# A four-layer graph network: start registers loaded per fourteen pairs, and distinct rows in empty edge slots

## The chip, the core and the metric

One core of one Trainium2 chip runs the whole program. Its engines are TensorE (PE; PEld is its weight load), VectorE (DVE), ScalarE (ACT), GpSimd (POOL) and SyncE (SP), each with a sequencer of its own (DVEq is VectorE's), and 16 DMA engines move the data. The metric is the device time of one execution in microseconds (us); the median of several executions is compared.

## The reference, cut to what matters

The network has 50,000 nodes of 64 features and 50,000 edges, sorted by destination. Each of four layers normalises the node rows, sends them along the edges, sums them at the far end, transforms the sums and adds the result to `x`:

```python
h = jnp.maximum(_layernorm(x, axis=-1), 0.0)
...
out = jax.ops.segment_sum(msg, col, num_segments=n) + b     # L0, L1, L3: by destination
...
edge_in = jnp.concatenate([h[row], h[col], radial], axis=1) # L2: a two-layer MLP on every edge
e = jax.nn.silu(edge_in @ We1 + be1)
e = jax.nn.silu(e @ We2 + be2)
...
agg = jax.ops.segment_sum(e, row, num_segments=h.shape[0])  # L2: by source
```

Destinations come as sorted data; sources are uniformly random.

## The kernel before, in words

**Set-up.** Edges are loaded, degrees are counted by matmuls, and for every column of 128 edges the start of the four-tile window that holds its destinations is written as a word offset into `window_start`. For the edge order of L2, `edges_by_src` in DRAM has 128 x 592 slots of one 16-byte record: the row of the edge's far node, its key within its bucket, and its radial term in three parts. SP first fills all slots with -1 from the tile `minus` (line 471). POOL later scatters the 50,000 real records over them (line 606), so that each bucket of 256 source nodes begins at a whole column of 128 slots. The other 25,776 slots stay as they were filled.

**Node stages.** Between the edge loops the nodes pass in 28 chunks. They are not touched here.

**Destination loops of L0, L1, L3.** 196 pairs of columns per layer. ScalarE copies a pair's row numbers and keys (lines 794 and 795), POOL gathers the pair's 2 x 128 rows with two indirect DMAs (line 616), VectorE makes one-hot matrices (line 1196; in L0 also a bucket one-hot, line 1204) and splits the rows in three bfloat16 parts (lines 1213 and 1216), TensorE multiplies them (line 1505), and VectorE adds the two window sums to `aggregate` at a column that stands in a register (line 1227). Row buffers form a ring of seven pairs: ScalarE writes pair q's row numbers when pair q-7 has been summed.

VectorE's program for this is `turn_of` (line 1229). One turn covers seven pairs; turns 1 to 26 are the body of a hardware loop. A turn begins with one instruction (line 1232) by which VectorE's sequencer loads fourteen starts from `window_start` into registers. Then, for each pair s, it makes the one-hots and splits the rows of pair s+1 and folds pair s.

**Source loop of L2.** 148 quads of columns. For quad q, ScalarE's `sorted_rows` (lines 813 to 815) turns the records to row numbers, with Relu, so that an empty slot's -1 becomes row 0; POOL gathers four times 128 rows of `table_b` (line 625); VectorE adds them to TensorE's expanded sum (line 1285, `pre`); ScalarE's silu, attention and more follow. ScalarE's order in step s is: row numbers of quad s, then work on quads s-2 and s, then the silu of quad s-1, then the attention of s-2. So row numbers of quad s come after the silu of quad s-2, which needs that quad's gathered rows. An empty slot's key is -1, so its one-hot is all zero and nothing that was gathered for it reaches a sum. VectorE and SP load sixteen bucket starts per four quads (lines 1313 and 492).

Of the kernel before, what the change touches and what calls it, by code (L numbers as in the profile page):

```python
# [34 lines left out]
D = 64  # L35
C = 392
# [8 lines left out]
PAIRS = C // 2  # L45
RING = 7
CHUNK = 14
CHUNKS = C // CHUNK
# [77 lines left out]
def gnn_kernel(nc, x, src, dst, edge_attr, W0, b0, prelu_a, W1, b1, We1, be1, We2, be2, Wa, ba,  # L126
# [12 lines left out]
    with ExitStack() as ctx:  # L139
# [3 lines left out]
        def sem(name):  # L143
            return ctx.enter_context(nc.semaphore(name))
# [75 lines left out]
        bias_raw, bias_rest, bias_low = (part(BIAS_WIDE)[0:3, :] for _ in range(3))  # L220
        minus = part(SLOTS)
        wr_raw, wr_rest, wr_low = (part(D)[0:RAD, :] for _ in range(3))
# [83 lines left out]
        bias_split, rest_made, rows_split = sem("bias_split"), sem("rest_made"), sem("rows_split")  # L306
        zero_ready, filled = sem("zero_ready"), sem("filled")
        signed, counts_made, counts_summed, bucket_step, buckets_flipped, group_hot, ranked, placed = (
# [131 lines left out]
        def _(sp):  # L440
# [27 lines left out]
            sp.dma_start(xs_by_tile[:, NODE_TILES + 1, :], zero[:, 0:D]).then_inc(x_copied, 16)  # L468
            by_src_rows = by_src.rearrange("(p t) d -> p (t d)", p=P)
            for k in range(4):  # L470
                sp.dma_start(by_src_rows[:, k * SLOTS:(k + 1) * SLOTS], minus).then_inc(filled, 16)
            sp.wait_ge(x_copied, X_COPIES)
# [101 lines left out]
        def _(pool):  # L574
            nc.gpsimd.iota(tmpi[0], [[1, WP]], base=0, channel_multiplier=0)
            nc.gpsimd.iota(e_int[0][:, 0:1], [[0, 1]], base=0, channel_multiplier=1)
            nc.gpsimd.iota(e_int[0][:, 1:2], [[0, 1]], base=DUMP, channel_multiplier=1)
            nc.gpsimd.iota(row_of_i, [[-3, 4]], base=0, channel_multiplier=1)
            nc.gpsimd.memset(epsc[:, :], EPS)
# [83 lines left out]
        def _(act):  # L663
# [49 lines left out]
            for n in range(5):  # L713
# [93 lines left out]
                def sorted_rows(q, slot, turn):  # L807
                    four = bass.ds(4 * q, 4)
                    by_slot = smeta.rearrange("p (t d) -> p t d", d=4)
                    halves = smeta.bitcast(BF16).rearrange("p (t d) -> p t d", d=8)  # L810
                    if not (isinstance(q, int) and q < RQ):
                        act.wait_ge(pre_made, q - RQ + 1)
                    nc.scalar.activation(q_int[slot], by_slot[:, four, 0], ACT.Relu)
                    nc.scalar.copy(q_key[slot], by_slot[:, four, 1])
                    nc.scalar.copy(q_rad[slot][:, 0:9 * RQ].rearrange("p (w a k) -> p w a k", w=3, k=3),
                                   halves[:, four, 4:7].unsqueeze(1).to_broadcast([P, 3, 4, 3])).then_inc(rows_ready, 1)
# [47 lines left out]
        def _(dve):  # L864
# [9 lines left out]
            nc.vector.memset(ones[:, :], 1.0)  # L874
            nc.vector.memset(minus, -1.0)
            nc.vector.memset(zero[:, :], 0.0).then_inc(zero_ready, 1)
# [8 lines left out]
            link = linker(dve, setup_step, 0)  # L885
            dve.wait_ge(iota_done, 1)
            link(nc.vector.tensor_copy(colf, tmpi[0][:, 0:P]))
            link(nc.vector.tensor_copy(col16[:, :], tmpi[0]))
# [197 lines left out]
            for n in range(5):  # L1086
# [132 lines left out]
                def fold(q, slot, starts, l=l):  # L1219

                    g = KEYED[l] * PAIRS + q
                    dve.wait_ge(window_summed, g + 1)
                    for j in range(2):
                        if not (isinstance(g, int) and 2 * g + j == 0):
                            dve.wait_ge(folded, 2 * g + j)
                        at = agg[:, bass.ds(starts[2 * slot + j], WD)]
                        nc.vector.tensor_tensor(at, at, p_win[third[slot]][:, j * WD:(j + 1) * WD],  # L1227
                                                ALU.add).then_inc(folded, 1)

                def turn_of(t, final=False, l=l):  # L1230

                    starts = nc.values_load_multi_w_load_instructions(  # L1232
                        window[0:1, bass.ds(t * (2 * RING), 2 * RING)], engines=(mybir.EngineType.DVE,), min_val=0,
                        max_val=(C - WIN) * D,
                        skip_runtime_bounds_check_because="the set-up keeps every start within 0..(C - WIN) * D")[1]
                    for s in range(RING):
                        if not (final and s == RING - 1):
                            if l == L0:
                                bucket_hots(t * RING + s + 1, (s + 1) % RING)
                            window_one_hots(t * RING + s + 1, (s + 1) % RING)  # L1240
                            split_rows(t * RING + s + 1, (s + 1) % RING, t + (s + 1) // RING)
                        fold(t * RING + s, s, starts)

# [100 lines left out]
                turn_of(0)  # L1344
                with dve.Fori(1, PAIRS // RING - 1) as t:
                    turn_of(t)
                turn_of(PAIRS // RING - 1, final=True)
                dve.wait_ge(folded, 2 * PAIRS * (KEYED[l] + 1))
# [291 lines left out]
```

## Time and profile before

| | us |
|---|---|
| median of 3 executions | 3769.08 (3768.91 to 3770.70) |
| profiled execution, its own time | 3777.21 |
| its span, first to last instruction | 3775.4 |
| L0, L1, L3 destination loops, by POOL's gathers | about 561, 496, 495 |
| L2 source loop, by POOL's gathers | about 847 |

A row of a profile gives times in us unless marked ns; busy time is that of an engine, and "issue" as the end of an idle time means that no wait on another engine ended it. TensorE's granted clock (PEclk) is a share of 2.4 GHz; its two levels are 1.2 and 2.4 GHz, so a mean between 0.5 and 1 is a mixture.

### The profile page before, as it was taken

Reading aid. Unit: us, or ns where it says so; the run is one execution under the profiler, and the core shown is the slowest. Engines: PE = TensorE matmul, PEld = TensorE weight load, DVE = VectorE, ACT = ScalarE, POOL = GpSimd, SP = SyncE. Lnnn points to the kernel's source line nnn. Section 1 sums busy time; section 2 is a strip of 40 time slices with the busy share of each in tenths; the row PEclk is TensorE's granted clock in tenths of the full one; section 3 lists DMA queues with packets and bytes.
Section 4 is the critical chain, followed back from the end, with each engine's and each line's share of the span. In section 5 each row is a group of like instructions: output and inputs, shape, how many; then the busy total and the mean of one; then the engine's idle time right before and its main releaser. Section 6 shows DMA issues by size and latency. Waiting matters only on the chain.

```text
span 3775.4 us, 97854 instructions
## 1 busy us (share of the span) xinstructions
PE 2442.8 (65%) x29666; PEld 1921.1 (51%) x29666; DVE 2805.8 (74%) x7157; ACT 1425.6 (38%) x4474; POOL 2311.7 (61%) x2254
## 2 busy tenths in 40 slices
PE   5770166666566355555777577878777896555559
PEld 3440055555455245555555466666665554554547
DVE  8988878878799677777788366666654597777776
ACT  6992233333333111110677355555543342111102
POOL 0000166766577777777778677676654597777770
PEclk9995588888765555555899799898887897555559
DMA  6004311111145211111577444444468685111119
GB/s 163 0 0 146 131 23 23 24 23 23 31 157 164 84 26 26 26 26 26 195 262 257 127 100 98 95 102 95 95 80 69 124 279 167 26 26 26 26 25 272
DMA packets 320077, 346.36 MB, mean 92 GB/s; under 512 B 160381, under 2 KB 237328, under 8 KB 319888
## 3 DMA queue, kind: packets, MB, share of 16 engines
q1 hardware_dynamic: 248610, 286.43, 24.3%
q0 software_dynamic: 69120, 58.87, 12.7%
q8 instruction: 29, 0.48, 0.1%
q10 hardware_dynamic: 2286, 0.31, 0.1%
q14 instruction: 32, 0.26, 0.0%
HBM read 208.52 MB, written 149.69 MB: 95 GB/s over the span
## 4 chain that ended last, share of the span: by engine, by line
issue 24%; POOL 22%; DVE 20%; PE 18%; ACT 6%; DMA 5%; DVEq 5%; ACTq 1%; POOLq 0%; SPq 0%
POOL edges_by_src L606 12%; POOL arena L616 8%; DMA arena<-table,arena 4%; DVE arena L1196 3%; ACT arena L700 3%; DVE aggregate L1227 3%; DVEq L1232 3%; PE psum L1563 2%; PE psum L1597 2%; PE psum L1586 2%; DVE arena L1204 2%; PE psum L1579 2%; PE psum L1505 2%; POOL arena L625 2%; DVE arena L1213 2%
## 5 line engine op out<-in xcount | busy, mean ns | idle before, releaser
L616 POOL DMA_INDIRECT arena<-table,arena x1176 | 1133.8, 964 | 868.4 <-ACT arena L795 545.9
L1505 PE MATMUL psum<-arena 128*128 128x64 bf16 x14112 | 772.9, 229 | 529.7 <-DVE arena L1216 529.4
L1505 PEld LDWEIGHTS psum<-arena 128*128 128x128 bf16 x14112 | 687.2, 122 | 636.5 <-issue 521.1
L625 POOL DMA_INDIRECT arena<-table_b,arena x592 | 563.5, 952 | 291.5 <-issue 168.0
L1227 DVE TENSOR_TENSOR aggregate<-aggregate,psum 128x256 f32 x1176 | 491.3, 418 | 80.2 <-PE psum L1505 2.5
L606 POOL DMA_INDIRECT edges_by_src<-meta,position x392 | 452.2, 1153 | 147.8 <-issue 127.2
L1196 DVE TENSOR_SCALAR arena<-col,arena 128x512 bf16<-128x512 f16 x1176 | 378.5, 364 | 141.3 <-issue 95.9
L794 ACT COPY arena<-src_row 128x2 int32 (+1 forms) x588 | 112.0, 190 | 892.8 <-PE psum L1505 876.4
L802 ACT ACTIVATE arena<-psum,minus_big 128x196 bf16<-128x196 f32 x392 | 162.5, 419 | 350.8 <-PE psum L1534 350.8
L1532 PE MATMUL psum<-base_digit,select 98*128 98x196 f16 x784 | 147.5, 289 | 146.3 <-DVE arena L1204 145.7
L1213 DVE TENSOR_TENSOR arena<-arena 128x128 f32<-128x128 f32 x588 | 172.6, 294 | 87.9 <-DMA arena<-table,arena 87.5
L700 ACT ACTIVATE arena<-arena 128x393 f16<-128x393 f16 x392 | 223.1, 618 | 12.7 <-PE psum L1370 2.0
L1324 DVE TENSOR_TENSOR aggregate<-aggregate,psum 128x128 f32 x592 | 169.3, 286 | 58.5 <-PE psum L1597 0.2
L1285 DVE TENSOR_TENSOR arena<-psum,arena 128x256 f32<-128x256 f32 x148 | 62.6, 423 | 186.1 <-DMA arena<-table_b,arena 182.7
L1438 PEld LDWEIGHTS psum<-bd_W,arena 128*128 128x128 f32 x1176 | 178.7, 239 | 41.6 <-issue 41.6
L1438 PE MATMUL psum<-bd_W,arena 128*128 128x128 f32 x1176 | 197.4, 334 | 0.0
L743 ACT ACTIVATE arena<-arena 128x896 f32<-128x896 f32 x112 | 106.4, 950 | 233.0 <-DVE arena L1138 233.0
L1425 PE MATMUL psum<-ident_wa,arena 128*128 128x128 f32 x784 | 129.8, 317 | 97.5 <-DVE arena L1092 86.9
L1216 DVE TENSOR_TENSOR arena<-arena 128x128 bf16<-128x128 f32 x588 | 171.8, 292 | 20.3
L1532 PEld LDWEIGHTS psum<-base_digit,select 98*128 (+1 forms) x784 | 80.8, 108 | 171.0 <-issue 155.9
L1368 PE MATMUL psum<-arena 128*128 128x392 f16 x392 | 129.0, 329 | 54.5 <-DVE arena L957 45.4
L1425 PEld LDWEIGHTS psum<-ident_wa,arena 128*128 128x128 f32 x784 | 106.7, 164 | 112.8 <-DVE arena L1092 78.0
(239 smaller groups left out, 5247.4 us busy)
## 6 DMA issues: line engine op xcount, KB each, us to landing
arena<-x_scratch SPq DMA_DIRECT2D x140, 448.0 KB, 4.1
arena<-table_a SPq DMA_DIRECT2D x592, 96.0 KB
x_scratch<-arena SPq DMA_DIRECT2D x84, 448.0 KB, 2.8
table<-aggregate SPq DMA_DIRECT2D x56, 448.0 KB, 2.5
table<-arena SPq DMA_DIRECT2D x56, 448.0 KB, 2.6
arena<-table,arena POOLq DMA_INDIRECT x1176, 2.5
table_a<-arena SPq DMA_DIRECT2D x28, 672.0 KB, 3.8
table_b<-arena SPq DMA_DIRECT2D x28, 448.0 KB, 4.7
```

Source lines behind the costliest of these rows:

```text
L606: nc.gpsimd.indirect_dma_start(out=by_src[:, :], out_offset=bass.IndirectOffsetOnAxis(ap=position[:, :].bitcast(I32)[:, t:t + 1], axis=0), ...
L616: nc.gpsimd.indirect_dma_start(out=e_raw[slot][:, j * D:(j + 1) * D], out_offset=None, in_=table[l][:, :], in_offset=bass.IndirectOffsetOn ...
L625: nc.gpsimd.indirect_dma_start(out=q_b[slot][:, j * D:(j + 1) * D], out_offset=None, in_=table_b[:, :], in_offset=bass.IndirectOffsetOnAxi ...
L700: last = nc.scalar.activation(src_signs(slot, j), col_half, ACT.Sign, scale=-1.0, bias=e_meta[slot][:, 8 + 4 * j + 3:8 + 4 * j + 4])
L1196: last = nc.vector.tensor_scalar(e_win[third[slot]][:, j * WP:(j + 1) * WP], col16[:, :], e_flt[slot][:, j:j + 1], None, ALU.is_equal)
L1213: nc.vector.tensor_tensor(e_rest[slot], e_raw[slot], upper(e_raw[slot]), ALU.subtract).then_inc(rest_made, 1)
L1216: nc.vector.tensor_tensor(e_low[slot], e_rest[slot], upper(e_rest[slot]), ALU.subtract).then_inc(rows_split, 1)
L1227: nc.vector.tensor_tensor(at, at, p_win[third[slot]][:, j * WD:(j + 1) * WD], ALU.add).then_inc(folded, 1)
L1425: last = nc.tensor.transpose(pair(dest, j), pair(from_, j), ident)
L1438: last = nc.tensor.matmul(pair(dest, j), pair(rows_T_, j), bd[{1: "W0", 2: "W1", 3: "Wn2", 4: "W3"}[n]][:, :], start=False, stop=(j in (3, ...
L1505: last = nc.tensor.matmul(p_win[third[slot]][:, j * WD + b * D:j * WD + (b + 1) * D], e_win[third[slot]][:, j * WP + b * P:j * WP + (b + 1 ...
L1532: nc.tensor.matmul(to, select[k][0:HALF_PAIRS, bass.ds(r, 1)].to_broadcast([HALF_PAIRS, P]), base_digits[k][:, half, j, :], start=(k == 0) ...
```

## The change

VectorE's turn covers fourteen pairs instead of seven, and loads 28 starts at once. The load now stands in the turn's first pair behind the one-hots and ahead of the split. The loop over turns runs from 1 to 12. The ring of seven row buffers stays, and slots and semaphore counts are taken modulo it.

```diff
+TURN = 2 * RING
...
                 def turn_of(t, final=False, l=l):
-                    starts = nc.values_load_multi_w_load_instructions(
-                        window[0:1, bass.ds(t * (2 * RING), 2 * RING)], engines=(mybir.EngineType.DVE,), min_val=0,
...
-                    for s in range(RING):
-                        if not (final and s == RING - 1):
+                    for s in range(TURN):
+                        nxt, at = t * TURN + s + 1, (s + 1) % RING
+                        more = not (final and s == TURN - 1)
+                        if more:
                             if l == L0:
-                                bucket_hots(t * RING + s + 1, (s + 1) % RING)
-                            window_one_hots(t * RING + s + 1, (s + 1) % RING)
-                            split_rows(t * RING + s + 1, (s + 1) % RING, t + (s + 1) // RING)
-                        fold(t * RING + s, s, starts)
+                                bucket_hots(nxt, at)
+                            window_one_hots(nxt, at)
+                        if s == 0:
+                            starts = nc.values_load_multi_w_load_instructions(
+                                window[0:1, bass.ds(t * (2 * TURN), 2 * TURN)], engines=(mybir.EngineType.DVE,),
...
+                        if more:
+                            split_rows(nxt, at, t * (TURN // RING) + (s + 1) // RING)
+                        fold(t * TURN + s, s, starts)
...
-                with dve.Fori(1, PAIRS // RING - 1) as t:
+                with dve.Fori(1, PAIRS // TURN - 1) as t:
```

The empty slots of `edges_by_src` are filled with a valid row instead of -1: the filler of partition p and record i is row 392 p + 2 i + 1 for i from 0 to 147, with key -1 and radial parts 0, and the same 148 records fill each quarter of the 592. Relu becomes a plain copy.

```diff
+            nc.gpsimd.iota(filler_row, [[2, SLOTS // 4]], base=1, channel_multiplier=C)
...
-            nc.vector.memset(minus, -1.0)
...
             dve.wait_ge(iota_done, 1)
+            by_record = filler.rearrange("p (t d) -> p t d", d=4)
+            nc.vector.tensor_copy(by_record[:, :, 0], filler_row)
+            nc.vector.memset(by_record[:, :, 1], -1.0)
+            nc.vector.memset(by_record[:, :, 2:4], 0.0).then_inc(filler_ready, 1)
...
+            sp.wait_ge(filler_ready, 1)
             for k in range(4):
-                sp.dma_start(by_src_rows[:, k * SLOTS:(k + 1) * SLOTS], minus).then_inc(filled, 16)
+                sp.dma_start(by_src_rows[:, k * SLOTS:(k + 1) * SLOTS], filler).then_inc(filled, 16)
...
-                    nc.scalar.activation(q_int[slot], by_slot[:, four, 0], ACT.Relu)
+                    nc.scalar.copy(q_int[slot], by_slot[:, four, 0])
```

## Rows read from the trace of the kernel before

**Rows 1.** The page's first part: engine, busy us, share, instructions.

```profile
PE 2442.8 (65%) x29666; PEld 1921.1 (51%) x29666; DVE 2805.8 (74%) x7157; ACT 1425.6 (38%) x4474; POOL 2311.7 (61%) x2254
```

**Rows 2.** The page's chain that ended last, shares by engine.

```profile
issue 24%; POOL 22%; DVE 20%; PE 18%; ACT 6%; DMA 5%; DVEq 5%; ACTq 1%; POOLq 0%; SPq 0%
```

**Rows 3.** Engines by stretch: L0 loop; L2 loop before its last columns; these.

```profile
core 0: us, PE busy (x) PEld busy (x) DVE busy (x) ACT busy (x) POOL busy (x), PEclk, DMA share, GB/s
463.00:1010.00 547.00, 362.52 (x5824) 292.11 (x5823) 442.37 (x1359) 211.55 (x1160) 375.27 (x386) 0.83 0.13 23
...
2592.00:2772.00 180.00, 143.30 (x2214) 114.42 (x2213) 113.70 (x401) 96.22 (x300) 128.22 (x135) 0.93 0.45 98
2772.00:2964.00 192.00, 139.01 (x1712) 110.83 (x1712) 90.06 (x308) 74.97 (x230) 96.84 (x102) 0.75 0.84 63
```

**Rows 4.** POOL's gathers, stretches 455:1010 (L0), 1290:1790 (L1): busy, mean ns, idle before.

```profile
L616 POOL DMA_INDIRECT arena<-table,arena x387 | 376.4, 973 | 177.9 <-issue 101.0 <-ACT arena L795 76.9
...
L616 POOL DMA_INDIRECT arena<-table,arena x389 | 373.9, 961 | 118.5 <-issue 107.3 <-ACT arena L795 11.3
```

**Rows 5.** Line 1232, ns min/median/max: all its loads; two in succession.

```profile
L1232 DVEq TENSOR_LOAD <-window_start x84: 1314/2256/3195, 460.6 to 3662.2; - x84
...
L1232 DVEq TENSOR_LOAD <-window_start x1: 3182/3182/3182, 479.7 to 479.7; - x1
...
L1232 DVEq TENSOR_LOAD <-window_start x1: 1333/1333/1333, 500.3 to 500.3; - x1
```

**Rows 6.** VectorE in order of time at turns' ends: start, us, idle before.

```profile
478.96 0.96 DVE L1227 TENSOR_TENSOR aggregate<-aggregate,psum 128x256 f32 x2
483.20 0.57 DVE L1204 TENSOR_TENSOR arena<-col,meta 128x392 bf16<-128x392 f16 x1 [3.28 <-issue]
...
484.21 0.29 DVE L1213 TENSOR_TENSOR arena<-arena 128x128 f32<-128x128 f32 x1
...
485.62 0.56 DVE L1204 TENSOR_TENSOR arena<-col,meta 128x392 bf16<-128x392 f16 x1
...
499.25 0.96 DVE L1227 TENSOR_TENSOR aggregate<-aggregate,psum 128x256 f32 x2
501.97 0.57 DVE L1204 TENSOR_TENSOR arena<-col,meta 128x392 bf16<-128x392 f16 x1 [1.75 <-issue]
...
522.53 0.57 DVE L1204 TENSOR_TENSOR arena<-col,meta 128x392 bf16<-128x392 f16 x1 [3.54 <-issue]
```

**Rows 7.** Line 1313: loads of sixteen registers, ns min/median/max.

```profile
L1313 DVEq TENSOR_LOAD <-bucket_start x37: 1097/1100/1117, 2131.5 to 2959.6; - x37
```

**Rows 8.** POOL's gathers of L2, stretches 2105:2772 and 2772:2965: as rows 4.

```profile
L625 POOL DMA_INDIRECT arena<-table_b,arena x491 | 467.3, 952 | 201.0 <-issue 141.2 <-ACT arena L815 59.8
...
L625 POOL DMA_INDIRECT arena<-table_b,arena x102 | 97.2, 953 | 90.8 <-ACT arena L815 63.7 <-issue 27.1
```

**Rows 9.** DMA queues, stretches 2200:2500 and 2772:2964: packets, MB, share of 16 engines.

```profile
q0 software_dynamic: 7200, 7.39, 17.5%
...
q0 software_dynamic: 3305, 3.39, 67.1%
q1 hardware_dynamic: 12761, 8.71, 16.7%
```

**Rows 10.** VectorE's waits, stretches 2112:2772 and 2772:2965: us, times, longest.

```profile
DVE arena L1285 <- DMA arena<-table_b,arena: 110.0, 80, 3.6
...
DVE arena L1285 <- DMA arena<-table_b,arena: 75.5, 25, 5.0
```

**Rows 11.** VectorE in order of time: the last `pre` of L2.

```profile
2964.27 0.42 DVE L1285 TENSOR_TENSOR arena<-psum,arena 128x256 f32<-128x256 f32 x1 [3.11 <-DMA arena<-table_b,arena]
```

**Rows 12.** VectorE's first memset of 592 words; its wait for the edges.

```profile
3.10 0.55 DVE L875 MEMSET arena<- 128x592 f32 x1
...
DVE arena L903 <- DMA arena<-in_edge_attr: 1.4, 1, 1.4
```

**Rows 13.** DMA queues, stretch 800:1000 (inside L0's loop): all that were active.

```profile
q0 software_dynamic: 4512, 4.63, 13.0%
```

More of the change, by code:

```diff
@@ L220, in gnn_kernel @@
         bias_raw, bias_rest, bias_low = (part(BIAS_WIDE)[0:3, :] for _ in range(3))
-        minus = part(SLOTS)
+        filler = part(SLOTS)
+        filler_row = part(SLOTS // 4).bitcast(I32)
         wr_raw, wr_rest, wr_low = (part(D)[0:RAD, :] for _ in range(3))
@@ L306, in gnn_kernel @@
         bias_split, rest_made, rows_split = sem("bias_split"), sem("rest_made"), sem("rows_split")
-        zero_ready, filled = sem("zero_ready"), sem("filled")
+        zero_ready, filler_ready, filled = sem("zero_ready"), sem("filler_ready"), sem("filled")
         signed, counts_made, counts_summed, bucket_step, buckets_flipped, group_hot, ranked, placed = (
@@ L1226, in fold @@
                         at = agg[:, bass.ds(starts[2 * slot + j], WD)]
-                        nc.vector.tensor_tensor(at, at, p_win[third[slot]][:, j * WD:(j + 1) * WD],
+                        nc.vector.tensor_tensor(at, at, p_win[third[slot % RING]][:, j * WD:(j + 1) * WD],
                                                 ALU.add).then_inc(folded, 1)
                 def turn_of(t, final=False, l=l):
-                    starts = nc.values_load_multi_w_load_instructions(
-                        window[0:1, bass.ds(t * (2 * RING), 2 * RING)], engines=(mybir.EngineType.DVE,), min_val=0,
-                        max_val=(C - WIN) * D,
-                        skip_runtime_bounds_check_because="the set-up keeps every start within 0..(C - WIN) * D")[1]
-                    for s in range(RING):
-                        if not (final and s == RING - 1):
-                            if l == L0:
-                                bucket_hots(t * RING + s + 1, (s + 1) % RING)
-                            window_one_hots(t * RING + s + 1, (s + 1) % RING)
-                            split_rows(t * RING + s + 1, (s + 1) % RING, t + (s + 1) // RING)
-                        fold(t * RING + s, s, starts)
+                    for s in range(TURN):
+                        nxt, at = t * TURN + s + 1, (s + 1) % RING
+                        more = not (final and s == TURN - 1)
+                        if more:
+                            if l == L0:
+                                bucket_hots(nxt, at)
[3 more added lines that the diff above has]
+                                window[0:1, bass.ds(t * (2 * TURN), 2 * TURN)], engines=(mybir.EngineType.DVE,),
+                                min_val=0, max_val=(C - WIN) * D,
+                                skip_runtime_bounds_check_because="the set-up keeps every start within 0..(C - WIN) * D"
+                            )[1]
+                        if more:
+                            split_rows(nxt, at, t * (TURN // RING) + (s + 1) // RING)
+                        fold(t * TURN + s, s, starts)
                 def stragglers(l=l):
@@ L1344, in _ @@
                 turn_of(0)
-                with dve.Fori(1, PAIRS // RING - 1) as t:
+                with dve.Fori(1, PAIRS // TURN - 1) as t:
                     turn_of(t)
-                turn_of(PAIRS // RING - 1, final=True)
+                turn_of(PAIRS // TURN - 1, final=True)
                 dve.wait_ge(folded, 2 * PAIRS * (KEYED[l] + 1))
```

## The prediction

> **What bounds the kernel now.** I read four views in turn. The page's first part names no owner: VectorE is busy 74%, TensorE 65%, POOL 61% [rows 1]. The page's chain of waits shares the end out between POOL, VectorE, TensorE and "issue" [rows 2], so the limit changes from stage to stage and must be read by stretch. The two edits lie in the three destination loops and in L2's source loop.
>
> In the destination loops POOL's gathers are the other candidate. In L1 a gather takes 0.961 us and the idle time before it is 118.5 / 389 = 0.305 us, where 0.30 is the plain step from one to the next: POOL never waits [rows 4], and L1 runs at POOL's pace, 1.266 us a gather, 35.4 us for 14 pairs. (L3's row is alike.) In L0 the same group shows 177.9 us of idle for 387 gathers, 61.8 us over 0.30 each, and the waits name ScalarE's row numbers, which wait for ring slots [rows 4]; VectorE is busy 442 us of 547, POOL 375 [rows 3]. VectorE sets L0's pace.
>
> Why, the order of time shows. VectorE's normal pair takes 485.62 - 483.20 = 2.42 us, but at a turn's end it stands still for 3.28, 1.75 and 3.54 us with "issue" as the cause [rows 6]. Two turns take 522.53 - 483.20 = 39.3 us, where fourteen pairs of 2.42 are 33.9. The gap holds the load of start registers. Its time comes in two kinds, 3.18 and 1.33 us, and over all 84 loads the minimum is 1.31, the maximum 3.20 and the median halfway [rows 5]: every second turn is slow. Turn t reads fourteen words from word 14 t on, so the odd turns begin 8 bytes off a 16-byte boundary of the tile.
>
> In L2 POOL works nearly all the time up to 2772: in 491 gathers it waits 59.8 us on ScalarE. In the last 102 gathers it waits 63.7 us [rows 8]. There the DMA share rises from 0.45 to 0.84 while the rate falls from 98 to 63 GB/s [rows 3]. The gathers' queue took 17.5% of 16 engines x 300 us for 7200 packets, 0.117 us each, and then 67.1% of 16 x 192 us for 3305 packets, 0.624 us each [rows 9]: five times as long for the same bytes. The code gives the difference: behind the real records come columns of nothing but empty slots, and all their 128 indices are row 0. VectorE's `pre` waits for landings 75.5 us in 25 quads there, against 110.0 us in 80 before [rows 10].
>
> **Part one, turns of 14.** Removed are fourteen loads per layer, seven of them slow. The new load takes 28 words from word 28 t on, the same starts as the fast even turns. Its price is not in the trace. A load of sixteen registers takes 1.10 us [rows 7], 0.275 per four. Fourteen at 1.33 are three such fours and two singles of 0.25; fourteen at 3.18 are 0.227 each. So 28 in fours cost 7 x 0.275 = **1.93 us**; below, 28 at 1.33 per fourteen would be 2.67; the upper end is 28 x 0.227 = 6.4. I take 1.93, because start and kind are those of the nearest rows.
>
> The load's place hides part of it. A sequencer runs ahead of its engine: the load of 479.7 began [rows 5] while the fold ran to 478.96 + 0.96 = 479.92 [rows 6]. From a bucket one-hot to the split is 484.21 - 483.20 = 1.01 us of queued engine work; I let 0.75 of it cover the load (ends 0 and 1.01). So 14 pairs of L0 cost VectorE 33.9 + 1.93 - 0.75 = 35.1 us. POOL's pace is then what is late next: 28 x (0.973 + 0.30) = 35.6 us [rows 4]. L0 becomes bound by POOL. Of its 61.8 us of excess I leave 12, for the ring's first fill and for steps that are longer now and then, since L1, which is at this pace, keeps 1.8: **-50 us**. At a load of 2.67 VectorE needs 35.8, at the other ends of load and cover up to 36.6, which is 39.3 - 36.6 = 2.7 a turn: -38 to -54.
>
> In L1 and L3 the loads are covered by the ring of gathered rows already, and POOL has no wait to give back: 0, with an upper end of 2 us each. The fold of the first pair now queues behind the load, the one-hots no longer do; no other engine issues anything at that place.
>
> The Trainium skill ("Runtime: NRT & Kernel Launch", Instruction fetch mechanics) says that a register load costs about 200 ns a register even in bulk. By it 28 registers cost an estimated 5.6 us, and the fourteen pairs 33.9 + 5.6 - 0.75 = 38.8; the rows agree with it on the slow turns alone (227 ns a register, against 69 in the load of sixteen).
>
> **Part two, distinct rows.** Row 0 goes; every index of an empty slot becomes a row of its own within the gather. The same number of gathers, packets and bytes stays. Direct reads with a constant stride over the 128 partitions (`table_a`, 12761 packets in 16.7% of 16 x 192 us, 0.040 us each) show no penalty beside them [rows 9], so I expect the 0.117 us of ordinary gathers, though they are rows of another size.
>
> Then the last 102 gathers go at the pace of the others. Their idle time over 0.30 a step is 90.8 - 30.6 = 60.2 us; the 491 before have 201.0 - 147.3 = 53.7, which is 11 for 102 [rows 8]: **-49 us**. The last `pre` waits 3.11 us for a landing with no gather left to issue [rows 11]: -3. The third columns of the buckets are mostly empty too, and late landings there, of which the 110.0 us of waits speak [rows 10], cause part of the 53.7; the rest is the loop's start and dips of the clock, which is granted at 0.93 [rows 3]. The ends are 0 and 40; nothing in the rows divides them, and I take a third of the 53.7: -18. L2 together: **-70 us**, between -52 and -92. What is late next is POOL again, 4 x 1.25 us a quad.
>
> **The rest.** The added cast and two memsets stand on VectorE ahead of a 1.4 us wait for the edges, and a 0.55 us memset goes [rows 12]: 0, at most 0.5 without that cover. The iota on POOL feeds the same slack. SP's fill DMAs queue behind the copies of x, far later than the filler is ready: 0. Relu against copy on ScalarE: 0 either way.
>
> **Sum.** 3777.2 of the profiled execution - 50 - 70 = 3657; that execution stands 8.1 us above the median of 3769.1, so the forecast is **3649 us**. With both parts at their ends, -90 to -146, it is 3623 to 3679.
>
> **Rivals.**
> (a) The long load costs as singles do, 6.4 us. Then 14 pairs take 33.9 + 6.4 - 0.75 = 39.5, as now, L0 gives nothing, and the time is 3769 - 70 = 3699. For it: every second load is priced so. Against: those begin off the boundary, and the new ones don't. Chance 0.12. The rule of 200 ns a register in the Trainium skill is this rival, somewhat milder.
> (b) The empty columns stay slow, because the filler rows of one gather lie at one stride and meet somewhere in memory. Then only L0 counts: 3719. Against it stand the quick strided reads [rows 9]. Chance 0.06.
> (c) Slower: the doubled body of VectorE's loop no longer stays in the engine's instruction memory, and each of 42 turns waits F us for it. Now nothing is fetched inside the loop: from 800 to 1000 only the gathers' queue is active [rows 13]. With F, L0's 14 turns change by 35.1 + F - 39.3 each; L1 and L3, where VectorE's pair is about 0.5 shorter for want of the bucket one-hot [rows 6] and 35.4 - 14 x 1.92 - 1.2 leaves some 7 us to spare, lose F - 7 each in 28 turns. The gain of 70 is eaten at 14 (F - 4.2) + 28 (F - 7) = 70, F = 7.8. At F = 10 the time is 3769 - 70 + 81 + 84 = 3864. A fetch that costs so much is not seen. Chance 0.03. The Trainium skill (the same page and section) says that a taken branch to code outside the two blocks held stalls on a fetch; no row here shows one.
> (d) The parts do nothing that shows, for instance because ScalarE's order of work holds L2 and POOL's own pace L0: 3769. Chance 0.04.
>
> **How the numbers follow.** The main case has 0.75. Its own range is 3623 to 3679; with (a) and a few us beyond it the range is 3625 to 3702, which holds about 0.85. A measurement here tells 0.2%, 7.5 us, from no change. Faster: 0.75 + 0.12 + 0.06 = 0.93; same 0.04; slower 0.03.
>
> **What would show it.** Right: line 1232 with 42 loads of about 1.9 us of one kind; VectorE's stop there near 1.2 us; POOL's wait on line 795 in L0 down from 76.9 to below 20 us, L0's gathers near 511 us; L1 and L3 unchanged; in L2's last 102 gathers a DMA share near 0.45 and waits near 15 us. Wrong: loads of over 3 us, instruction packets inside the loops, or a DMA share that stays above 0.6.

## The result, and the profile after

The changed kernel takes **3637.86 us** (3636.78 to 3647.18, four executions) against 3768.99 us (3768.69 to 3770.70, four): ratio **0.9657**, 95% interval 0.9642 to 0.9673, 131 us less. The forecast was 3649 us, 120 less. The profiled execution took 3647.18 us with a span of 3645.4, which is 130.0 less than the span of before; the stages below add up to that.

| stretch, from POOL's first and last gather | before | after | difference |
|---|---|---|---|
| L0 | 560.65 | 514.56 | -46.1 |
| between L0 and L1 | 289.5 | 297.6 | +8.1 |
| L1 | 495.94 | 496.76 | +0.8 |
| between L1 and L2 | 318.8 | 320.8 | +2.0 |
| L2, first 492 gathers | 663.0 | 629.9 | -33.1 |
| L2, last 100 | 184.0 | 128.3 | -55.7 |
| between L2 and L3 | 220.6 | 214.1 | -6.5 |
| L3 | 494.62 | 495.08 | +0.5 |

So the time came from the two stages where it was looked for, L0 and L2, and one stretch between gave 8 us back. The page of the changed kernel, first part and chain:

```profile
PE 2387.8 (66%) x29666; PEld 1871.5 (51%) x29666; DVE 2812.0 (77%) x7159; ACT 1421.7 (39%) x4474; POOL 2303.6 (63%) x2255
...
DVE 25%; issue 22%; PE 17%; POOL 15%; DMA 8%; ACT 8%; DVEq 3%; ACTq 1%; POOLq 0%; SPq 0%
```

Against [rows 1] and [rows 2] no engine lost work: VectorE is busy 2812 us as before. What fell is idle time, and in the chain POOL's share (22% to 15%) and VectorE's sequencer (5% to 3%).

The register loads, line 1247 (1232 before), ns min/median/max:

```profile
L1247 DVEq TENSOR_LOAD <-window_start x42: 1848/1853/1874, 460.2 to 3514.3; - x42
```

They are 42 of one kind, where [rows 5] had 84 of two kinds. VectorE around one of them, in order of time (start, us, idle before):

```profile
496.32 0.97 DVE L1234 TENSOR_TENSOR aggregate<-aggregate,psum 128x256 f32 x2
497.24 0.57 DVE L1211 TENSOR_TENSOR arena<-col,meta 128x392 bf16<-128x392 f16 x1
497.73 0.66 DVE L1203 TENSOR_SCALAR arena<-col,arena 128x512 bf16<-128x512 f16 x2
499.58 0.29 DVE L1220 TENSOR_TENSOR arena<-arena 128x128 f32<-128x128 f32 x1 [1.20 <-issue]
```

The stop is 1.20 us once in fourteen pairs, against 3.28 and 1.75 in two turns of seven [rows 6]. POOL's gathers, by stretches 455:960 (L0), 1255:1752 (L1), 2070:2707 and 2706:2840 (both L2): busy, mean ns, idle before:

```profile
L620 POOL DMA_INDIRECT arena<-table,arena x385 | 369.9, 961 | 135.7 <-issue 106.8 <-ACT arena L799 28.9
...
L620 POOL DMA_INDIRECT arena<-table,arena x389 | 374.7, 963 | 118.5 <-issue 100.6 <-ACT arena L799 18.0
...
L629 POOL DMA_INDIRECT arena<-table_b,arena x493 | 469.2, 952 | 187.5 <-issue 135.3 <-ACT arena L819 52.2
...
L629 POOL DMA_INDIRECT arena<-table_b,arena x101 | 96.0, 950 | 33.8 <-issue 28.4 <-ACT arena L819 5.5
```

Read the idle time against 0.30 us a gather. L0: 135.7 - 115.5 = 20.2 us are left of the 61.8 in [rows 4]. L1 is as it was. L2's end: 33.8 - 30.3 = 3.5 us are left of 60.2 [rows 8]. In the third row 25.9 us are a wait at the start of the loop (below), so its excess inside the loop is 187.5 - 25.9 - 147.6 = 14.0.

The stretches of [rows 3] in the changed kernel (L0; L2 ahead of its last columns; these):

```profile
core 0: us, PE busy (x) PEld busy (x) DVE busy (x) ACT busy (x) POOL busy (x), PEclk, DMA share, GB/s
463.00:960.00 497.00, 345.62 (x5784) 274.40 (x5781) 444.05 (x1347) 210.96 (x1156) 369.03 (x385) 0.88 0.14 26
2560.00:2706.00 146.00, 117.32 (x1913) 93.18 (x1911) 97.50 (x345) 81.84 (x260) 109.20 (x116) 0.99 0.42 104
2706.00:2836.00 130.00, 104.38 (x1659) 82.19 (x1655) 84.92 (x301) 70.92 (x223) 95.47 (x101) 0.97 0.38 92
```

In the last columns of L2 the DMA share is 0.38 instead of 0.84, at 92 GB/s instead of 63. TensorE's granted clock rose with it, from 0.75 to 0.97 of 2.4 GHz, and that goes with the rows: in the last columns it is 0.72 in experiment 1, which has the turns alone, and 0.97 in experiment 2, which has the rows alone. The queues of 2706:2838:

```profile
q1 hardware_dynamic: 12672, 8.66, 24.0%
q0 software_dynamic: 3254, 3.33, 13.1%
```

The gathers' 3254 packets take 0.131 x 16 x 132 / 3254 = 0.085 us each, against 0.624 in [rows 9]. VectorE's waits for landings, stretches 2076:2706 and 2706:2840 (us, times, longest):

```profile
DVE arena L1297 <- DMA arena<-table_b,arena: 103.6, 89, 2.7
...
DVE arena L1297 <- DMA arena<-table_b,arena: 21.3, 19, 2.3
```

At the end the waits fell from 75.5 to 21.3 us [rows 10]. Ahead of it they hardly fell, though 33 us came out of that stretch: how long an engine waits does not say how long the stage is.

### The profile page after: what moved, and what is told of

The parts are those of the page before. It is cut to its first block, busy times and chain, and to the rows that moved or that the text cites. A ratio compares the mean times of both kernels' runs of the same rounds, so it can differ in the third digit from the quotient of the medians.

```text
span 3645.4 us, 97487 instructions
## 1 busy us (share of the span) xinstructions
PE 2387.8 (66%) x29666; PEld 1871.5 (51%) x29666; DVE 2812.0 (77%) x7159; ACT 1421.7 (39%) x4474; POOL 2303.6 (63%) x2255
## 4 chain that ended last, share of the span: by engine, by line
DVE 25%; issue 22%; PE 17%; POOL 15%; DMA 8%; ACT 8%; DVEq 3%; ACTq 1%; POOLq 0%; SPq 0%
POOL arena L620 7%; DMA arena<-table,arena 6%; POOL edges_by_src L610 6%; ACT arena L704 4%; PE psum L1517 3%; DVE aggregate L1234 3%; DVE arena L1203 3%; DVE arena L1152 2%; DVE arena L1211 2%; DVE arena L1137 2%; DVE arena L1220 2%; POOL arena L629 2%; DMA arena<-table_b,arena 2%; PE psum L1575 2%; PE psum L1450 2%
## 5 line engine op out<-in xcount | busy, mean ns | idle before, releaser
L610 POOL DMA_INDIRECT edges_by_src<-meta,position x392 | 447.0, 1140 | 145.2 <-issue 124.6
L1544 PE MATMUL psum<-base_digit,select 98*128 98x196 f16 x784 | 138.9, 276 | 86.3 <-DVE arena L1211 86.0
L825 ACT COPY arena<-psum 128x1024 bf16<-128x1024 bf16 x148 | 149.8, 1012 | 30.0 <-PE psum L1556 29.2
```

The source lines that it names most:

```text
L610: nc.gpsimd.indirect_dma_start(out=by_src[:, :], out_offset=bass.IndirectOffsetOnAxis(ap=position[:, :].bitcast(I32)[:, t:t + 1], axis=0), ...
```

## The experiments

Each diff is against the changed kernel. Stage times are from POOL's first to its last gather, as in the table above.

**1. The turns alone.** The fill of before comes back; no distinct rows.

```diff
-            nc.gpsimd.iota(filler_row, [[2, SLOTS // 4]], base=1, channel_multiplier=C)
...
-            nc.vector.memset(by_record[:, :, 2:4], 0.0).then_inc(filler_ready, 1)
+            nc.vector.memset(filler, -1.0).then_inc(filler_ready, 1)
...
-                    nc.scalar.copy(q_int[slot], by_slot[:, four, 0])
+                    nc.scalar.activation(q_int[slot], by_slot[:, four, 0], ACT.Relu)
```

> The turns of 14 alone, with the old filling of -1 and Relu. Theory (the two parts act in different loops and do not meet): L0's gathers take about 515 us as in the changed kernel, L2's about 847 as before, and the time is 3769 - 46 = 3723, give or take 8. Rival (the parts share the gain, or most of it comes from the stages between): L2's gathers below 835 or L0's above 530.

Measured: 3724.44 us, ratio 0.9879 (0.9852 to 0.9907), 41.9 less than the 3766.34 beside it. L0 takes 514.1 us; L2's parts, 658.3 and 179.7, are 9 us less in sum than those of before, though no line of L2's code differs: so much an L2 with like rows differed between two profiles, and what made it so is not known. POOL's gathers in L2's last columns (2736:2916):

```profile
L628 POOL DMA_INDIRECT arena<-table_b,arena x100 | 95.5, 955 | 85.5 <-ACT arena L818 59.0 <-issue 26.5
```

The wait on ScalarE's row numbers is all there again. L0's 46.5 us are where the gain of the turns lies.

**2. The rows alone.** Turns of seven with the load at their head.

```diff
-TURN = 2 * RING
+TURN = RING
...
+                    starts = nc.values_load_multi_w_load_instructions(
...
                     for s in range(TURN):
```

> The distinct rows alone, with turns of seven and their loads at the head. Theory: L0's gathers about 561 us as before, L2's about 758, the time 3769 - 89 = 3680, give or take 8; together with the turns alone the savings add to the 131 us of the whole change within 10. Rival: the savings of the two parts do not add.

Measured: 3683.6 us, ratio 0.9776 (0.975 to 0.9802), 82.7 less. L0 takes 561.0 us, L2 628.9 and 127.9. Its loads, and its gathers at the end of L2 (2742:2870):

```profile
L1239 DVEq TENSOR_LOAD <-window_start x84: 1312/2258/3199, 460.3 to 3569.6; - x84
...
L629 POOL DMA_INDIRECT arena<-table_b,arena x100 | 94.9, 949 | 33.4 <-issue 28.7 <-ACT arena L819 4.6
```

41.9 + 82.7 = 124.6 us, against 131 for the whole: the two parts add, within what the runs can tell.

**3. The load's place.** Fourteen pairs, but the load at the turn's head, as in the kernel before. This asks whether the place is worth anything, or the ring of gathered rows covers it.

```diff
+                    starts = nc.values_load_multi_w_load_instructions(
...
                     for s in range(TURN):
...
-                        if s == 0:
-                            starts = nc.values_load_multi_w_load_instructions(
```

> The changed kernel with the load of 28 registers moved back to the head of its turn. Theory (the place hides 0.75 us of the load, and VectorE is within 1 us a turn of POOL's pace in L0): the load still takes 1.85 us, VectorE's stop grows from 1.20 to about 2.2 us, a turn of L0 from 36.0 to between 36.3 and 37, L0's gathers take 518 to 527 us, and the time is 4 to 13 us longer. Rival (the ring of seven covers the stop in either place): L0's gathers at 515 and no difference. L1 and L3 the same in both.

Measured: 3656.9 us, ratio 0.9708 (0.9683 to 0.9734), which is 19 us above the changed kernel where 4 to 13 were expected. L0 takes 530.3 us where 518 to 527 were. VectorE around a load, and POOL in L0 (455:977):

```profile
533.75 0.97 DVE L1234 TENSOR_TENSOR aggregate<-aggregate,psum 128x256 f32 x2
536.97 0.57 DVE L1211 TENSOR_TENSOR arena<-col,meta 128x392 bf16<-128x392 f16 x1 [2.26 <-issue]
```

```profile
L620 POOL DMA_INDIRECT arena<-table,arena x387 | 372.9, 964 | 151.1 <-issue 113.6 <-ACT arena L799 37.5
```

The load is as long as before (median 1854 ns), but the stop grows from 1.20 to between 1.96 and 2.26 us, a turn of fourteen from 36.0 to some 37.0, and POOL's excess from 20.2 to 151.1 - 116.1 = 35.0 us. The place hides 0.8 to 1.1 us a turn in L0, and the ring does not cover it there: the place was worth 15.8 us of L0. The span of the profiled execution, the fastest of its four, is only 3.4 us longer than that of the changed kernel, as 8.3 us less lie between L0 and L1 and 6.6 less between L1 and L2; the last section takes up the 8.3.

**4. Two words off the boundary.** The same load of 28 from an address 8 bytes further, which all loads then share.

```diff
-        window = sb("window_start", [P, C], I32)
+        window = sb("window_start", [P, C + 2], I32)
...
-            link(nc.vector.tensor_copy(window[:, :], tmp))
+            link(nc.vector.tensor_copy(window[:, 2:C + 2], tmp))
...
-                                window[0:1, bass.ds(t * (2 * TURN), 2 * TURN)], engines=(mybir.EngineType.DVE,),
+                                window[0:1, bass.ds(t * (2 * TURN) + 2, 2 * TURN)], engines=(mybir.EngineType.DVE,),
```

> The changed kernel with the starts stored two words further on, so that every load of 28 begins 8 bytes off a 16-byte boundary. Theory (the address decides between loading four registers at a time and one at a time): every load takes about 28 x 0.227 = 6.4 us, a turn of L0 33.9 + 6.4 - 0.75 = 39.5, L0's gathers about 563 us, L1 and L3 little changed, the time about 3686. Rival (every second load was slow for another reason, such as the loop or the number of registers): the loads stay at 1.85 us and the time at 3638.

Measured: 3702.67 us, ratio 0.9821 (0.9793 to 0.9849). Its loads, the stop they make, and POOL in L0 (455:1020):

```profile
L1247 DVEq TENSOR_LOAD <-window_start x42: 6243/6250/6271, 460.5 to 3573.8; - x42
```

```profile
507.62 0.29 DVE L1220 TENSOR_TENSOR arena<-arena 128x128 f32<-128x128 f32 x1 [5.65 <-issue]
```

```profile
L620 POOL DMA_INDIRECT arena<-table,arena x386 | 370.6, 960 | 196.3 <-issue 102.7 <-ACT arena L799 93.6
```

Only the address differs, and the load takes 6.25 us instead of 1.85: 28 x 0.223 instead of 7 x 0.265. L0 takes 574.5 us, longer than before, L1 499.3 and L3 500.5. This is rival (a) made to happen. Its size was missed: 563 us of L0 and 3686 in all were expected. A turn takes 40.4 us where 33.9 + 6.4 - 0.75 = 39.5 were taken; that sum lacks the same 0.9 us a turn as the forecast's (below).

**5. Which rows may be alike.** Six fillers, one execution each, all with turns of fourteen. The edit is in the iota that makes the rows of partition p and record i (in eight_alike and eight_rows with one more step on VectorE, which shifts or masks p ahead of the sum); the parts of L2 are the first 492 gathers and the last 100. All times are those of the profiled execution, which in the changed kernel stands 9.3 us above the median.

| kernel | row | L2 | parts | time |
|---|---|---|---|---|
| changed | 392 p + 2 i + 1 | 758.2 | 629.9 + 128.3 | 3647.18 |
| neighbour_rows | p + 2 i + 1 | 757.4 | 629.4 + 128.0 | 3648.6 |
| same_128_rows | 392 p + 1, the same in every column | 758.1 | 630.1 + 128.0 | 3645.74 |
| eight_alike | 392 (p div 8) + 2 i + 1: 16 rows, each eight times in a run | 754.3 | 628.2 + 126.1 | 3642.71 |
| eight_rows | 392 (p mod 8) + 2 i + 1: 8 rows, each sixteen times | 762.0 | 633.6 + 128.4 | 3647.98 |
| one_row | 2 i + 1: all 128 alike, another row in each column | 795.0 | 655.2 + 139.8 | 3685.11 |
| row_1_everywhere | 1: all alike, the same row in each column | 834.5 | 654.3 + 180.2 | 3741.06 |

```diff
-            nc.gpsimd.iota(filler_row, [[2, SLOTS // 4]], base=1, channel_multiplier=C)
+            nc.gpsimd.iota(filler_row, [[2, SLOTS // 4]], base=1, channel_multiplier=0)
```

> The changed kernel, but the filler row is the same for all partitions of a column (2 i + 1) and differs between columns. Theory (128 reads of one address in one gather are what is slow): L2's gathers take about 845 us again, the last 102 of them about 184, and the time is about 3724. Rival (a row that comes back gather after gather, or the old record of -1, was the cause): L2's gathers stay near 758.

```diff
+            nc.gpsimd.iota(filler_row, [[2, SLOTS // 4]], base=1, channel_multiplier=1)
```

> The changed kernel, but the filler rows of one column are 128 rows that follow each other (p + 2 i + 1), 32 KB in all. Theory (distinct addresses suffice): L2's gathers stay near 758 us and the time near 3638. Rival (reads must be spread far over memory): the last gathers lie between 128 and 184 us, the time between 3645 and 3724.

```diff
+            nc.gpsimd.iota(filler_row, [[0, SLOTS // 4]], base=0, channel_multiplier=1)
...
+            link(nc.vector.tensor_scalar(filler_row, filler_row, 3, None, ALU.arith_shift_right))
```

> The changed kernel, but eight partitions in a row share a filler row: 16 rows in a column, each read eight times. Theory (the price goes with how many of a gather's 128 reads meet at one address): eight in place of 128 cost little, L2's gathers take 758 to 775 us. Rival (what counts is that the eight rows of one packet are alike): as slow as one row, near 845.

```diff
+            link(nc.vector.tensor_scalar(filler_row, filler_row, 7, None, ALU.bitwise_and))
```

> The changed kernel, but there are only eight filler rows in a column, by the partition modulo 8: each is read sixteen times, and eight partitions in a row have different ones. Theory (the number of reads at one address): slightly slower than eight alike, L2's gathers 760 to 790 us. Rival (alike within a packet of eight neighbours): no slower than distinct rows, 758.

```diff
+            nc.gpsimd.iota(filler_row, [[0, SLOTS // 4]], base=1, channel_multiplier=0)
```

> The changed kernel, but every filler record has the same row, 1, with its new valid form and without Relu. Run one_row has shown that one row per column, another in the next, brings back only 37 of the 89 us: a late landing of single columns, 3.3 us after issue instead of 2.15, but a tail of 140 us instead of 184. Theory (one row costs a gather its landing time; only where successive gathers all read the same row do they also queue behind each other, 1.87 us each): the tail is back at 180 to 184 us, L2's gathers at 838 to 847, the time near 3722. Rival (the old record of -1 or its Relu made the rest): as one_row, 795 and 3685.

```diff
+            nc.gpsimd.iota(filler_row, [[0, SLOTS // 4]], base=1, channel_multiplier=C)
```

> The changed kernel, but all columns have the same 128 filler rows, distinct within a column. Theory (it is reads of one row close together that queue, and one read of a row in every gather is far from that): no difference from the changed kernel, L2's gathers 754 to 760 us, the tail 126 to 129. Rival (a row that comes back in every gather is slow by itself): the tail above 135 us.

Measured: the table. The gathers' queue in the last columns, of one_row (2727:2867), row_1_everywhere (2738:2918), same_128_rows (2701:2829) and eight_rows (2702:2831):

```profile
q0 software_dynamic: 3179, 3.26, 34.5%
```

```profile
q0 software_dynamic: 3148, 3.24, 66.8%
```

```profile
q0 software_dynamic: 3181, 3.27, 11.2%
```

```profile
q0 software_dynamic: 3202, 3.28, 10.2%
```

With distinct rows, or few alike, the queue's packets take 10 to 13% of the engines' time, with like rows 34.5 and 66.8%.

The expectation for one_row failed both ways: 795 us of L2 is neither the 845 of one theory nor the 758 of its rival. The packets of the gathers' queue tell why: 32 belong to a gather, which has landed with the last of them; what follows is taken over the last 100 gathers. A gather of 128 like rows lands 3.3 us after its issue (an ordinary one 2.15), and landings follow each other at 1.40 us in the mean, 1.27 in the median, where POOL issues every 1.25. With one row for all columns they follow at 1.82 us, and a queue builds up: a landing comes 5.7 us after its issue in the median, 8.3 at the most. So two things count: that many reads within one gather are of one row, and that the next gather reads the same row again.

Row_1_everywhere shows that row 0 is nothing special, nor the old record of -1: its last gathers take 180.2 us, as expected. Its L2 of 834.5 us is 3.5 below the range expected, beside 838.0 in experiment 1. Its whole time is 19 us above the 3722 expected; 9.3 of that is the distance of a profiled execution from a median, and 8.6 lie between L0 and L1 (last section).

Neighbour_rows and same_128_rows came as their theories said. Eight_alike is faster than its theory had it (754.3 against 758 to 775). Eight_rows lies at the lower edge of its theory's 760 to 790 and 4 us from its rival's 758, which one execution cannot tell apart. So eight like rows of a gather in a run, or sixteen scattered, cost nothing that stands out of 5 us of L2; nor do the same 128 rows in every gather. (A packet holds four rows of 256 bytes, 7.39 MB in 7200 packets [rows 9], and not eight rows as the text of eight_alike has it.)

**6. Fewer scatters ahead of L1.** The stretch between L0 and L1 gave 8 us back, and POOL scatters there until L1 can begin. Of 392 scatters 190 stand ahead of L1; here it is 177.

```diff
-SCATTERS = (190, C)
+SCATTERS = (177, C)
```

> The changed kernel with 177 instead of 190 of POOL's scatters ahead of L1, the other 13 with those ahead of L2. In the changed kernel L1's first gather follows the last scatter at once, its row numbers being ready 33 us earlier, while L2's first gather comes 25.9 us after its last scatter. Theory (POOL's scatters set L1's start, and there is room ahead of L2): L1 starts 13 x 1.45 = 19 us earlier, L2 loses 0 to 5 us, and the time is 14 to 19 us shorter, near 3621. Rival (the stage ahead of L2 waits for the scatters as soon as they are later): no difference.

Measured: 3637.71 us, ratio 0.9654 (0.9634 to 0.9674): no difference from the changed kernel. POOL in order of time, the last scatter and the first gather of L1, and the first gather of L2:

```profile
1241.61 0.99 POOL L610 DMA_INDIRECT edges_by_src<-meta,position  x1 [0.30 <-issue]
1242.90 0.99 POOL L620 DMA_INDIRECT arena<-table,arena  x1 [0.30 <-issue]
...
2076.39 0.98 POOL L629 DMA_INDIRECT arena<-table_b,arena  x1 [7.75 <-ACT arena L819]
```

In the changed kernel these two gathers stand at 1259.28 and 2076.84, the second behind a wait of 25.90. L1 begins 16.4 us sooner, and L2 no sooner at all: the thirteen scatters come back ahead of L2, with more slow ones among them, so that the last one ends 17.7 us later and L2 begins 7.75 us behind it, as in the kernel before (8.0). The rival held: the stage waits for the scatters as soon as they are later. In the changed kernel's profile, 25.9 us behind the last scatter, something else was last: ScalarE works on the node chunks until 2064.55 there, and until 2035.74 here. So in that profile the scatters do not set L2's start, and it looks like chance that the two starts lie within 0.5 us of each other.

**7. Two loads that both start on the boundary.** Sixteen starts in the turn's first pair, twelve in its ninth, each half behind the one-hots.

```diff
-                        if s == 0:
+                        if s in (0, 8):
...
+                                window[0:1, bass.ds(t * (2 * TURN) + 2 * s, 16 if s == 0 else 2 * TURN - 16)],
```

> The changed kernel with the 28 starts loaded in two parts, 16 in the first pair of a turn and 12 in the ninth, both on a 16-byte boundary. Theory (VectorE's stop of 1.20 us still makes POOL wait in L0, 0.65 us over the plain step in every turn): the loads take 1.10 and 0.83 us, the stops fall to about 0.4 and 0.1 us, POOL's excess in L0 from 20 to about 11 us, and the time is 5 to 9 us shorter. Rival (L0 is at POOL's own pace already, and the waits only even out): less than 3 us.

Measured: **3630.28 us** (3626.06 to 3638.72), ratio 0.964 (0.9624 to 0.9656). Its loads, the stop at one of sixteen, and POOL in L0 (455:952):

```profile
L1247 DVEq TENSOR_LOAD <-window_start x84: 846/978/1121, 460.3 to 3524.4; - x84
```

```profile
498.35 0.29 DVE L1220 TENSOR_TENSOR arena<-arena 128x128 f32<-128x128 f32 x1 [0.45 <-issue]
```

```profile
L620 POOL DMA_INDIRECT arena<-table,arena x386 | 371.1, 961 | 126.6 <-issue 113.4 <-ACT arena L799 13.2
```

L0 takes 505.45 us, 9.1 less than in the changed kernel, whose L0 loop lay between 513.6 and 514.9 in seven other profiles with it. A turn takes 35.4 us, POOL's own pace. The whole time is 7.6 us lower, as expected; the two intervals overlap, so the whole alone would not settle it, and the stage does. This version has the lowest median of all; against the changed kernel it is L0 that shows it.

## Why the prediction was right, by its steps

**The load: 1.93 us forecast, 1.853 measured.** Seven fours of 0.265. That the kind of a load hangs on the start's boundary was read from alternate turns alone; experiment 4 shows it with nothing else changed. The Trainium skill ("Runtime: NRT & Kernel Launch", Instruction fetch mechanics) has about 200 ns a register even in bulk. The runs agree for loads off the boundary (223 ns a register) and not for loads on it (1853 / 28 = 66 ns), and it was there that the rule and the forecast parted by 3.7 us a turn.

**The cover: 0.75 us forecast, 0.65 measured.** The stop is 1.20 us of a load of 1.85; experiment 3 puts the worth of the place at 0.8 to 1.1 us.

**L0: -50 forecast, -46.1 measured.** The size is near, but the step "L0 becomes bound by POOL" did not come true. It took the longer of VectorE's 35.1 us a turn and POOL's 35.6. A turn measured 36.0, and VectorE still sets it. POOL waits in each turn for row numbers, which wait for a slot of the ring; VectorE hardly ever waits for rows in 463:960 (in L1, 1300:1750, 63.2 us in 131 waits):

```profile
502.79 0.94 POOL L620 DMA_INDIRECT arena<-table,arena  x1 [0.30 <-issue]
504.73 0.94 POOL L620 DMA_INDIRECT arena<-table,arena  x1 [1.01 <-ACT arena L799]
...
DVE arena L1220 <- DMA arena<-table,arena: 2.7, 5, 1.1
```

A longer stop also lengthens the turn by as much: 5.65 - 1.20 = 4.45 us more stop in experiment 4, and 40.4 - 36.0 = 4.4 more a turn. With 33.9 for the pairs and 1.20 for the stop VectorE's sum is the forecast's 35.1. The 0.9 us that it lacks stand in the order of time (bucket one-hots are line 1211; the turn begins with that of 497.24 above):

```profile
501.01 0.56 DVE L1211 TENSOR_TENSOR arena<-col,meta 128x392 bf16<-128x392 f16 x1
...
516.54 0.28 DVE L1220 TENSOR_TENSOR arena<-arena 128x128 f32<-128x128 f32 x1
...
517.96 0.56 DVE L1211 TENSOR_TENSOR arena<-col,meta 128x392 bf16<-128x392 f16 x1
518.99 0.34 DVE L1220 TENSOR_TENSOR arena<-arena 128x128 f32<-128x128 f32 x1
...
530.45 0.56 DVE L1211 TENSOR_TENSOR arena<-col,meta 128x392 bf16<-128x392 f16 x1
533.29 0.57 DVE L1211 TENSOR_TENSOR arena<-col,meta 128x392 bf16<-128x392 f16 x1 [0.27 <-issue]
```

The first pair takes 3.77 us, 0.15 more than a pair and the stop. Seven pairs take 2.42 each, up to 517.96, the next five 2.50, and the last, at whose end the loop begins anew, 2.84: together 36.05. In the five, line 1220 takes 0.33 us instead of 0.28, with no wait. Over the loop 71 of its 186 instructions start 1.2 us behind a gather's start, about when the next gather starts; they take 0.33 us, those at most other moments 0.28 to 0.29. So POOL's gathers seem to slow VectorE as soon as the two fall into step, which would make the pair 2.50, POOL's own pace; only the coincidence was seen. With the load cut in two (experiment 7) the stops shrink and the turn falls to POOL's pace. The 12 us of excess that I left became 20.2, of which a wait of 7.73 stands at the loop's start.

**L1 and L3: 0 forecast, +0.8 and +0.5 measured.** Their slack is real: even loads of 6.25 us made them only 2.5 and 5.4 us longer (experiment 4).

**L2, the last 102 gathers: -49 forecast, -55.7 measured** in the last 100. Their excess over the plain step fell to 3.5 us; the forecast had left 11, by the pace of the columns ahead, which itself improved. The wait of the last `pre` fell from 3.11 [rows 11] to

```profile
2836.48 0.42 DVE L1297 TENSOR_TENSOR arena<-psum,arena 128x256 f32<-128x256 f32 x1 [0.97 <-DMA arena<-table_b,arena]
```

-2.1 where -3 was forecast.

**L2, the mixed columns: -18 forecast, -33.1 measured.** This is the term that was mis-sized, still inside its bounds of 0 and 40. Of the excess of 53.7 us in [rows 8] 7.7 (a wait of 8.0 less the step) stood ahead of the loop's first gather, and of the remaining 46 only 14 are left. So two thirds were late landings of half-empty columns, not one third; experiment 5 shows that it is the like rows, whose first 492 gathers take 655.2 and 654.3 us with one row and 629.9 with distinct ones. That I gave the dips of the clock a share of their own was the flaw: the granted clock over this stretch is 0.92 before, 0.93 with the turns alone and 0.97 with the rows alone or both, so part of the dips go with the same late landings. Against experiment 1, whose L2 has the like rows too, the two terms are -28.4 and -51.4 instead of -33.1 and -55.7.

**The rest: 0 forecast, +3.6 measured,** from +8.1, +2.0 and -6.5 between the loops; the -6.5 holds the -2.1 of the last `pre`. The last section takes up the 8.1.

**The rivals.** (a) came true off the boundary alone. That 3702.67 us were measured where 3699 were forecast is luck: the forecast had L0 as before and L2 70 us shorter, and experiment 4's profile has L0 14 us longer than before and L2 89 shorter. (b): rows at one stride are as good as neighbours, 128.3 and 128.0 us at the end of L2. (c): the doubled body waits for nothing. In 500:955, inside L0's loop, the active queues are

```profile
q0 software_dynamic: 11239, 11.54, 13.5%
q8 instruction: 3, 0.05, 0.0%
q14 instruction: 2, 0.02, 0.0%
```

Two packets on the smaller instruction queue in some thirteen turns cannot be one per turn, and in the 500 us around L1, as around L3, there are three and four. (The break-even of this rival works out at F = 7.7 us, not 7.8, which changes nothing.) (d) is excluded by experiments 1 and 2.

The sum for the profiled execution was 3657 us, 10 above the measured 3647.2: L2 with its last `pre`, which the 70 include, gave 20.9 us more than forecast, L0 3.9 less, and all other stretches together cost 7.0 (20.9 - 3.9 - 7.0 = 10.0). So the total is only 10 off because the shortfall elsewhere hides half of L2's miss, which is luck. Of the signs named in advance these fell short: POOL's wait on its row numbers in L0 is 28.9 us, not below 20, L0's gathers take 514.6, not 511, and the landings at the end of L2 are waited for 21.3 us, not 15. One more microsecond comes from the profiled execution, which stands 9.3 above its median where 8.1 was taken.

## What to carry to other kernels

In these loops a register load is cheap in multiples of four words that start on a 16-byte boundary, so the count of a turn is chosen for alignment, and the load is put where the engine has work queued. Two short loads in two such places stop the engine less than one long one (0.45 us a turn against 1.20). An engine that a sum puts just below its rival's pace may still be the one that sets it: look at which of the two waits. Padding that gathers one row again and again is not free: give the empty slots different rows, of which eight to sixteen per gather sufficed here. Count what an excess consists of (start of the loop, late landings, the rest) before giving it to several causes, since a dip of TensorE's clock may be one of the others over again.

## What the runs showed of the hardware that was not expected

**Like rows in a gather.** By the landings of experiment 5 a single row read 128 times takes 1.82 us from landing to landing, 1820 / 128 = 14 ns a read, and gathers that read the same row stand in line behind each other; sixteen reads of each row show nothing beyond 4 us of L2.

**Scatters beside VectorE.** The 8.1 us between L0 and L1 are POOL's own. Its 190 scatters in that stretch, before (1012:1297.5) and after (965:1259.2):

```profile
L606 POOL DMA_INDIRECT edges_by_src<-meta,position x190 | 208.4, 1097 | 80.8 <-issue 60.3 <-DVE meta L1084 20.6
```

```profile
L610 POOL DMA_INDIRECT edges_by_src<-meta,position x190 | 216.3, 1138 | 81.0 <-issue 60.4 <-DVE meta L1091 20.6
```

They are busy 7.9 us longer, because 42 instead of 30 take longer than 1.3 us. One of these in the changed kernel, POOL and then VectorE:

```profile
1015.19 1.67 POOL L610 DMA_INDIRECT edges_by_src<-meta,position  x1 [0.30 <-issue]
...
1018.43 0.97 POOL L610 DMA_INDIRECT edges_by_src<-meta,position  x1 [0.30 <-issue]
```

```profile
1014.86 1.15 DVE L1124 SCALAR_TENSOR_TENSOR arena<-arena,beta 128x896 f32<-128x896 f32 x1
...
1018.41 1.15 DVE L1099 TENSOR_TENSOR arena<-aggregate,dinv 128x896 f32 x1
```

Of the slow scatters 27 start within line 1124 of the node chunks, and as many within the same line (1117) of the kernel before. The Trainium skill ("SBUF — State Buffer", Who interferes with whom) says that a VectorE instruction with two inputs in SBUF and a GpSimd instruction that reads SBUF hold each other up, the one that starts second waiting. The first pair of rows fits that; the scatter at 1018.43, which starts 0.02 us behind another instruction with two such inputs and takes 0.97 us, does not, unless the moment within the instruction decides. The twelve more in the changed kernel are others: seven take 1.79 to 1.90 us and start 0.03 to 0.14 us behind line 1099, where most take 0.97, and the other five, of 1.4 us, each follow one of them. It is not the rows that bring them (experiment 2 has 31 slow scatters, experiment 1 has 47), nor the turns by themselves: experiment 3, the changed kernel with its load elsewhere, has 30 and 289.3 us between the loops, as before, while row_1_everywhere has 58 and 306.2. What makes the two meet so closely, and why a few hundredths of a microsecond decide, stays open.
